# Spectral convolution and 3x3 convolution on an image batch: the mode-to-row transform in two pieces of 128 rows, spread over sixteen blocks

**Profile.** The page is one execution under the profiler, slowest core; times in us unless marked ns, Lnnn a source line. Parts: engine busy times, 40 slices in busy tenths (PEclk is TensorE's granted clock), DMA queues, the critical chain, the costliest instruction groups (busy, mean ns, idle before and its releaser), DMA issues.

```text
span 3314.9 us, 80733 instructions
## 1 busy us (share of the span) xinstructions
PE 2654.8 (80%) x29611; PEld 2219.4 (67%) x29611; DVE 2701.1 (81%) x3800; ACT 1791.2 (54%) x2339; POOL 1095.9 (33%) x821
## 2 busy tenths in 40 slices
PE   5999982333358997898899789879987997898999
PEld 2343342322348986896788589768967886897898
DVE  5778773222369997999899799979988997999999
ACT  4676751010145665566556566655655665566665
POOL 2443430000014432442444244334423442442444
PEclk9999996666769998999999899989989998999999
DMA  9999979999745644563656446555635654464555
GB/s 283 342 326 300 313 208 224 216 220 220 162 83 134 146 108 116 128 149 81 141 131 143 115 107 138 113 118 128 139 79 139 141 128 112 109 152 96 128 137 131
DMA packets 1222497, 529.15 MB, mean 160 GB/s; under 512 B 540120, under 2 KB 1211864, under 8 KB 1218136
## 3 DMA queue, kind: packets, MB, share of 16 engines
q1 hardware_dynamic: 1210420, 479.35, 62.5%
q10 hardware_dynamic: 10628, 37.75, 4.1%
q0 software_dynamic: 1184, 8.39, 0.6%
HBM read 370.25 MB, written 155.19 MB: 159 GB/s over the span
## 4 chain that ended last, share of the span: by engine, by line
DVE 42%; issue 13%; PE 7%; DMA 4%; ACT 3%; DVEq 2%; SPq 0%; ACTq 0%; POOLq 0%; POOL 0%
DVE b_vb L1189 9%; DVE b_zl L1194 7%; DVE b_vb L1190 6%; DVE b_ob L1212 5%; DVE b_ob L1207 4%; DMA b_xt<-x 4%; PE ps L839 4%; DVE b_ob L1208 4%; DVE b_th L1161 3%; PE ps L790 1%; PE ps L807 1%; ACT b_yb L962 1%; PE ps L813 1%; DVE b_xm L1067 1%; ACT b_oc L920 1%
## 5 line engine op out<-in xcount | busy, mean ns | idle before, releaser
L1304 POOL TENSOR_TENSOR b_vb<-b_yb 128x512 f32<-128x512 f32 x512 | 552.8, 1098 | 1699.2 <-ACT b_yb L962 1698.6
L969 ACT ACTIVATE b_zh<-b_vb 128x1024 f16<-128x1024 f32 x512 | 539.5, 1056 | 393.1 <-DVE b_vb L1190 301.9
L839 PE MATMUL ps<-b_wh,b_zh 128*128 128x192 f16 (+2 forms) x6080 | 634.0, 241 | 92.2 <-DVE b_ob L1212 86.1
L1194 DVE TENSOR_TENSOR b_zl<-b_vb,b_zh 128x1024 f16<-128x1024 f32 x512 | 627.1, 1234 | 22.6 <-ACT b_zh L969 21.5
L839 PE MATMUL ps<-b_wh,b_zl 128*128 128x192 f16 (+2 forms) x6080 | 628.6, 240 | 0.0
L839 PE MATMUL ps<-b_wl,b_zh 128*128 128x192 f16 (+2 forms) x6080 | 625.6, 239 | 0.0
L839 PEld LDWEIGHTS ps<-b_wh,b_zh 128*128 128x128 f16 x6080 | 496.9, 99 | 175.6 <-DVE b_ob L1212 99.1
L839 PEld LDWEIGHTS ps<-b_wh,b_zl 128*128 128x128 f16 x6080 | 501.7, 99 | 26.2
L839 PEld LDWEIGHTS ps<-b_wl,b_zh 128*128 128x128 f16 x6080 | 499.9, 99 | 25.3
L962 ACT ACTIVATE b_yb<-ps,b_sc 128x512 f32<-128x512 f32 x512 | 349.1, 688 | 246.8 <-PE ps L813 220.6
L1189 DVE TENSOR_TENSOR b_vb<-b_yb 128x256 f32<-128x256 f32 x512 | 364.6, 712 | 74.1 <-ACT b_yb L962 72.7
(11 more groups left out here) (162 smaller groups left out, 3099.4 us busy)
## 6 DMA issues: line engine op xcount, KB each, us to landing
room<-x SPq DMA_DIRECT2D x256, 512.0 KB, 5.7
b_xt<-x SPq DMA_DIRECT2D x256, 512.0 KB, 6.8
out<-b_ob SPq DMA_DIRECT2D x256, 512.0 KB
b_om<-modes_o ACTq DMA_DIRECT2D x32, 512.0 KB, 9.2
modes_o<-m_o ACTq DMA_DIRECT2D x64, 192.0 KB
modes_x<-a_xc POOLq DMA_DIRECT2D x8, 1024.0 KB, 5.9
room<-L_conv_w_pos_r SPq DMA_DIRECT2D x4, 2048.0 KB, 21.0
room<-L_conv_w_pos_i SPq DMA_DIRECT2D x4, 2048.0 KB, 29.0
```

The costliest lines, as they stand in the source:

```text
L839: last = nc.tensor.matmul(ps[:, CV + i, (row + q0) * C:(row + q1) * C], z[:, pair % RING, part, :], w[:, part, q0:q1, :].rearrange("p q o ...
L969: nc.scalar.activation(z_slot(zh, n), v_slot(n), ACT.Copy).then_inc(z_hi, 1)
L1194: v.tensor_tensor(z_slot(zl, n), v_slot(n), z_slot(zh, n), ALU.subtract).then_inc(z_lo, 1)
L1304: nc.gpsimd.tensor_tensor(vb[:, n % 4, :, 0:2, :], cols[:, :, :, 0:PH], cols[:, :, :, 1:1 + PH], ALU.subtract)\
```

**Starting point.**

| | us |
|---|---|
| median of 3 runs | 3321.66 (3318.91 to 3324.47) |
| the profiled execution, its time | 3316.61 |
| its span | 3314.9 |
| TensorE busy | 2654.8 (80%) |
| VectorE busy | 2701.1 (81%) |
| ScalarE busy | 1791.2 (54%) |
| GpSimd busy | 1095.9 (33%) |

**Reference program.**

```python
# x: (8, 256, 256, 64) float32; _gn is a group norm without affine, two channels per group
def _L0_conv_ref(u, w_pos_r, w_pos_i, w_neg_r, w_neg_i):
    u_ft = jnp.fft.rfft2(u, axes=(1, 2))
    w_pos = jax.lax.complex(w_pos_r, w_pos_i)
    w_neg = jax.lax.complex(w_neg_r, w_neg_i)
    top = _compl_mul2d(u_ft[:, :M1, :M2, :], w_pos)      # 32 x 32 modes, 64 -> 64 channels
    bot = _compl_mul2d(u_ft[:, h - M1:, :M2, :], w_neg)
    out_ft = jnp.zeros((b, h, wf, c), dtype=u_ft.dtype)
    out_ft = out_ft.at[:, :M1, :M2, :].set(top)
    out_ft = out_ft.at[:, h - M1:, :M2, :].set(bot)
    return jnp.fft.irfft2(out_ft, s=(h, w), axes=(1, 2)).astype(u.dtype)

x = x + _L0_conv_ref(_gn(x), L0_conv_w_pos_r, ...)
x = x + _L1_conv_ref(_gn(x), L1_conv_kernels, 0)         # 3x3, 64 -> 64 channels
```

**Modification.** The 256 rows are made in two pieces of 128: a bank now holds eight channels of 128 rows, and there are eight banks for a piece. `T_AT` sets one bank in each of sixteen blocks: blocks 0 to 7 of an image make the second piece of this image, blocks 17 to 24 the first piece of the next. Ahead of the first image only its first piece is made. TensorE reads the rows in `b_th` directly; the copies to `b_ts` and that buffer are gone. The load of the next image's modes moves from block 0 to block 8, and the scalar work that follows it moves to later blocks. The eight iterations of an image are written out; before, four of them were a loop.

```diff
+        NHB = 8
+        NTB = 2 * NHB
+        CT = C // (2 * NHB)
+        HH = H // 2
-        ts = sb("b_ts", [P, 4, RB, C], F32R)
-        T_AT = {(kk, i): [5 * kk + i + 1] for kk in range(BB - 1) for i in range(-1, NP)}
-        T_AT[BB - 2, NP - 1].append(NTB - 1)
+        TB0 = 6
+        t_slot = lambda bn, hf, q: q % TB0 if isinstance(bn, int) and bn == 0 and hf == 0 else q % 2
+        T_AT = {(n // BB, n % BB): (0, 1, n) for n in range(NHB)}
+        T_AT.update({((n + 17) // BB, (n + 17) % BB): (1, 0, n) for n in range(NHB)})
+        LOAD_XM, LOAD_OM, TURN, GROUP, NORMS, ROOTS, HIGH_W = (1, 1), (2, 0), ((2, 2), (2, 3)), (3, 2), (3, 3), (4, 0), (6, 1)
+        PIECES = ((2, 3), (3, 0), (3, 1), (3, 2), (3, 3), (4, 0), (6, 2), (6, 3))
...
-                for i in range(2):
+                for i in range(CT):
                     for half in range(2):
-                        c = 2 * q + i + half * (C // 2)
-                        last = nc.tensor.matmul(ps[64 * half:64 * half + 64, S0 + q % t_banks_of(bn), i * H:(i + 1) * H],
-                                                om[:, :, :, c].rearrange("p f y -> p (f y)"), con("eh"),
+                        c = CT * q + i + half * (C // 2)
+                        last = nc.tensor.matmul(ps[64 * half:64 * half + 64, S0 + t_slot(bn, hf, q), i * HH:(i + 1) * HH],
+                                                om[:, :, :, c].rearrange("p f y -> p (f y)"), con("eh")[:, hf * HH:(hf + 1) * HH],
                                                 start=True, stop=True)
...
-                pe.wait_ge(ts_ready, b * NB + it * BB + (n // 2 + 1) + GIVEN)
+                bank_of_image = 2 * BB * it + n
+                if bank_of_image % (NY // 2) == 0:
+                    pe.wait_ge(t_lo, b * NTB + (NHB + bank_of_image // (NY // 2) * NHB) + GIVEN)
...
-                                                ts[:, (n // 2) % 4, r:r + 2, :].rearrange("p r c -> p (r c)"), f[:, :],
+                                                th[:, r:r + 2, :].rearrange("p r c -> p (r c)"), f[:, :],
...
             def image(b, more=True):
-                body(b, 0, 0, more)
-                body(b, 1, 1, more)
-                body(b, 2, 2, more)
-                with pe.Fori(3, NIT - 1) as it:
-                    body(b, it)
-                body(b, NIT - 1, NIT - 1, more)
+                for it in range(NIT):
+                    body(b, it, it, more)
...
-            def t_high(bn, q):
-                if q == 0:
-                    act.wait_ge(ts_ready, bn * NB + GIVEN)
-                act.wait_ge(t_done, bn * NTB + (q + 1) + GIVEN)
+            def t_high(bn, hf, q):
+                if q == 0 and not (isinstance(bn, int) and bn == 0):
+                    act.wait_ge(y_done, (bn - 1) * NY + (hf + 1) * (NY // 2) + YG)
+                act.wait_ge(t_done, bn * NTB + (hf * NHB + q + 1) + GIVEN)
...
-            def rows(b, it, m):
-
-                act.wait_ge(y_done, b * NY + it * (2 * BB) + (2 * m + 2))
-                nc.scalar.activation(ts[:, m % 4, :, :], th[:, bass.ds(it * (BB * RB) + m * RB, RB), :].bitcast(F32), ACT.Copy)\
-                    .then_inc(ts_ready, 1)
...
-            def t_low(bn, q):
-                dve.wait_ge(t_hi, bn * NTB + (q + 1))
+            def t_low(bn, hf, q):
+                dve.wait_ge(t_hi, bn * NTB + (hf * NHB + q + 1))
+                rows = slice(hf * HH, (hf + 1) * HH)
                 for half in range(2):
-                    c = 2 * q + half * (C // 2)
+                    c = CT * q + half * (C // 2)
                     mine, other = slice(64 * half, 64 * half + 64), slice(64 * (1 - half), 64 * (1 - half) + 64)
-                    last = v.tensor_tensor(th[other, :, c:c + 2],
-                                           ps[mine, S0 + q % t_banks_of(bn), :].rearrange("p (c h) -> p h c", c=2),
-                                           th[mine, :, c:c + 2].bitcast(F32), ALU.subtract)
+                    last = v.tensor_tensor(th[other, rows, c:c + CT],
+                                           ps[mine, S0 + t_slot(bn, hf, q), :].rearrange("p (c h) -> p h c", c=CT),
+                                           th[mine, rows, c:c + CT].bitcast(F32), ALU.subtract)
...
-            for q in range(NTB):
-                t_bank(0, q)
+            for q in range(NHB):
+                t_bank(0, 0, q)
```

More of the change, by code:

```diff
@@ L657, in phase_b @@
     NOT = NKY // 8
-    NTB = C // 4
+    NHB = 8
+    NTB = 2 * NHB
+    CT = C // (2 * NHB)
+    HH = H // 2
     NF = 3
@@ L698, in phase_b @@
         rstd_ready, scale_ready, wh_ready, wl_ready = map(sem, ("rstd_ready", "scale_ready", "wh_ready", "wl_ready"))
-        t_done, t_hi, t_lo, ts_ready = map(sem, ("t_done", "t_hi", "t_lo", "ts_ready"))
+        t_done, t_hi, t_lo = map(sem, ("t_done", "t_hi", "t_lo"))
         y_done, y_evac, v_sum, v_diff = map(sem, ("y_done", "y_evac", "v_sum", "v_diff"))
@@ L713, in phase_b @@
         y_order = lambda last: [[n for n in (2 * kk + 3, 2 * kk + 4) if not (last and n >= 2 * BB)] for kk in range(BB)]
-        t_banks_of = lambda bn: 6 if isinstance(bn, int) and bn == 0 else 2
-        T_AT = {(kk, i): [5 * kk + i + 1] for kk in range(BB - 1) for i in range(-1, NP)}
-        T_AT[BB - 2, NP - 1].append(NTB - 1)
+        TB0 = 6
[4 more added lines that the diff above has]
+        PIECES = ((2, 3), (3, 0), (3, 1), (3, 2), (3, 3), (4, 0), (6, 2), (6, 3))
         @block.sync
@@ L778, in norm_sums, with t_bank @@
                 nc.tensor.matmul(ps[:, S0 + 1, 0:C], ones[:, :], diag[:, :], start=True, stop=True).then_inc(mrow_done, 1)
-            def t_bank(bn, q):
-                if q == 0:
+            def t_bank(bn, hf, q):
+                if hf == 0 and q == 0:
                     pe.wait_ge(om_fixed, bn + 1)
                     pe.wait_ge(fro_ready, bn + 1)
-                if q >= t_banks_of(bn):
-                    pe.wait_ge(t_lo, bn * NTB + (q - t_banks_of(bn) + 1) + GIVEN)
-                for i in range(2):
+                first = isinstance(bn, int) and bn == 0 and hf == 0
+                if first and q >= TB0:
+                    pe.wait_ge(t_lo, q - TB0 + 1 + GIVEN)
+                if not first and (hf == 1 or q >= 2):
+                    pe.wait_ge(t_lo, bn * NTB + (hf * NHB + q - 1) + GIVEN)
+                for i in range(CT):
                     for half in range(2):
-                        c = 2 * q + i + half * (C // 2)
-                        last = nc.tensor.matmul(ps[64 * half:64 * half + 64, S0 + q % t_banks_of(bn), i * H:(i + 1) * H],
-                                                om[:, :, :, c].rearrange("p f y -> p (f y)"), con("eh"),
+                        c = CT * q + i + half * (C // 2)
+                        last = nc.tensor.matmul(ps[64 * half:64 * half + 64, S0 + t_slot(bn, hf, q), i * HH:(i + 1) * HH],
+                                                om[:, :, :, c].rearrange("p f y -> p (f y)"), con("eh")[:, hf * HH:(hf + 1) * HH],
                                                 start=True, stop=True)
@@ L810, in y_bank @@
                 for k in range(2):
-                    r = (n % 2) * 4 + 2 * k
+                    r = 4 * bank_of_image + 2 * k
                     for f in (fi_hi, fi_lo):
                         last = nc.tensor.matmul(ps[:, bank, k * W:(k + 1) * W],
-                                                ts[:, (n // 2) % 4, r:r + 2, :].rearrange("p r c -> p (r c)"), f[:, :],
+                                                th[:, r:r + 2, :].rearrange("p r c -> p (r c)"), f[:, :],
                                                 start=False, stop=(f is fi_lo and k == 1), skip_group_check=True)
@@ L857, in body @@
                         if i == 1:
[L858 to L861, removed]
+                            if at in TURN:
+                                for q in range(NOT // 2):
+                                    turn_modes(b + 1, NOT // 2 * TURN.index(at) + q)
+                            if at == GROUP:
                                 group_sums(b + 1)
-                            if at == (2, 1):
+                            if at == NORMS:
                                 norm_sums(b + 1)
[L865 to L870, removed]
-            def image(b, more=True):
-                body(b, 0, 0, more)
-                body(b, 1, 1, more)
-                body(b, 2, 2, more)
-                with pe.Fori(3, NIT - 1) as it:
-                    body(b, it)
-                body(b, NIT - 1, NIT - 1, more)
+                            ahead, hf, q = T_AT.get((number, kk), (2, 0, 0))
+                            if ahead == 0 or ahead == 1 and more:
+                                t_bank(b + ahead, hf, q)
+                        if last and more and kk == BB - 1:
+                            for n in {1: (0, 1), 2: (2,)}.get(i, ()):
+                                y_bank(b + 1, 0, n)
+            def image(b, more=True):
+                for it in range(NIT):
```

(68 more changed lines are left out.)

**Forecast.** Inside an image VectorE and TensorE were both taken as full, VectorE setting the pace by a hair. From 3322 us, minus 88 at seven changes of image, plus 26 on TensorE: about 3260 us, 8 times in 10 within 3200 to 3312.

**After the run.** The edit hardly moved the run time (+0.31%).

The changed kernel takes 3330.47 us (median of 20 runs, 3320.3 to 3341.63), the kernel before 3321.11 us in the same series (3315.5 to 3329.68): 9.4 us more, a ratio of 1.0031, with a 95% interval of 1.0021 to 1.0041. It is slower, by a little, where a gain of about 60 us was forecast.

What follows compares the result with a forecast made beforehand.

Steps and rivals of the forecast that it cites:

- That x load has a head start.: At block 8, the moved mode load may stall an x load anew, but less, as that load starts earlier; no size given.
- What it takes from the path is the round trips and the collision: At seven changes of image, two-PSUM-bank round trips and colliding loads go: 12 to 13 of 19.9 us back, about 88 us.
- the 19.9 us of idle time: VectorE's idle time at the change of image, in the 120 us from 1530: 4.4, 13.5 and 2.0 us together.
- 26 us are lost: On TensorE, twice the matmuls of half width: 1.5 us a bank for 1.16, 0.2 us on the path for 128 banks.
- The strongest way to the other side: TensorE limits all sixteen blocks at 2.1 us a bank: 122 us more, time 3356 us; any slower result had chance 0.10.

**Why the prediction was wrong.**

In this part "block n" is the stretch of VectorE's work from one combination of products to the next, 32 in an image. All block sums were worked out from the traces.

**The main cause.** The forecast counted on getting back the time that is lost where the load of the next image's modes leaves together with a load of x. The change moved that collision and did not remove it. It used to cost VectorE 9.8 us of idle time in block 1 of six images (58.9 us with the 0.1 of image 0). After the change it costs 8.7 us in block 9 of the same six images, and 9.0 us in image 0, which had none before: 61.2 us. That it is this collision is shown by two edits that take it away. With the mode load issued one block later the changed kernel took 3263.9 us, and with each x load put ahead of the store before it 3275.9 us, for 3330.5. Either gives 55 to 67 us, six or seven times the loss that was measured.

Why the kernel became slower at all, by 9.4 us, can be summed in the two traces from the first mode load to the last combination, 2400.8 us before and 2408.9 after. The start up to the first combination gives 11.1 us back, image 0 costs 12.3 more, images 1 to 6 give 0.8 back each, and the last image costs 11.9 more. The start and the last image cancel; what stays is image 0, and 8.8 of its 12.3 us are the new stall.

With the schedule of the change alone (mode load and scalar work moved, loops written out, the banks left where they were) the kernel took 3341.1 us, 20 us more than before. The schedule is what costs, and the rest of the change gives about 11 us back. But only about 6 of the 20 us are the collision; the others are open, see below.

**"That x load has a head start."** This is the step that failed. The prediction expected a smaller stall at the new place, as the x load of block 8 would leave well before the modes, and gave it no term in its sum. In image 2 (1657 us) both leave within 0.05 us. SyncE issues in order, a store stands ahead of the load, and the store waits for VectorE's last combination; the load left 5.5 us after TensorE was done with the buffer. The start of the two transfers could have been read from the trace of the kernel before: there too they left within 0.4 us of one another, at 1580.2 and 1580.6. Given a head start of 6.6 us, by putting each x load ahead of the store before it, the stall was gone and the kernel took 3275.9 us, which is inside the range that was forecast. So the mechanism that the prediction had in mind is right, and its premise was not. The Trainium skill says, in "DMA: Bandwidth & Descriptors", section "Issuing engines are not separate DMA queues", that transfers started by different engines end up on the same 16 DMA engines and interleave. By that rule the trace agrees: the x load, whose halves of 512 KB have a median of 6.9 us to landing, took 17.75 us beside 2 MB from another queue.

**"What it takes from the path is the round trips and the collision": 12 to 13 us per change of image.** As the price of both together this was not far off: 9.8 us were the collision, and the round trips were the small part. In the kernel before, VectorE waited for ScalarE's half of a bank 14.1 us in all, 2.0 per change of image. VectorE's waits from 990 us on:

```profile
DVE b_th L1161 <- ACT b_th L941: 14.1, 22, 1.1
```

In blocks 27 to 29, where 13 of the 16 banks were made, VectorE was idle for 0.3, 0.4 and 0.9 us; TensorE waited there, VectorE hardly did. The rest of the 19.9 us of idle time that the prediction counted at a change of image is mainly idle time in blocks 30 and 31, where the scales and weights are switched and which the prediction rightly kept: blocks 29 to 31 lost 7.5 us before and 6.3 after. Also, the collision could be taken away six times at most, not seven, as image 0 had none. With the schedule held equal, spreading the banks and reading in place took an image from 302.4 us to 299.6: blocks 27 to 31 became 24 us shorter, and the sixteen blocks that got a bank 22 us longer. VectorE was near its limit at both places, and work moved from one full stretch to another costs about what it cost.

**"26 us are lost" on TensorE.** Not found. With twice as many matmuls of half the width, the 96 banks from 1400 us on take TensorE 113.2 us for 112.7, or 1.2 us a bank where 1.5 was estimated, and in the blocks that make one VectorE is idle for 0.1 us. The strongest way to the other side, TensorE as the limit at 2.1 us a bank and a time of 3356 us, is refuted by the same numbers. The time did end on that side of the kernel before, but not for that reason.

**The ends.** Eight banks fewer ahead of the first image: from the first mode load to the first combination it takes 73.6 us for 84.7, 11 us less. The last image makes eight banks that it did not make: 235.3 us for 223.4, 12 us more. The two cancel; the prediction had neither.

**What stays open.** With the schedule alone each of images 1 to 6 took another 2.0 us and image 0 another 10.7 us, 8.4 of them idle time in block 9. In that one trace the blocks that make banks (27 to 31) are idle for about 1.4 us more per image than before, although the scalar work that stood there is partly gone; which of the moved pieces does it was not tried. Nor is it shown what spreading the banks is worth without any collision. With the mode load one block later in both kernels the changed one is 16.5 us faster, but there the kernel before keeps a stall of 4.2 us in block 3 of six images and 3.9 us in image 0. The late start of the changed kernel's profiled execution (first mode load at 917.1 us, for 908.2 before) is taken as scatter: the traces of the four other kernels, with the same code up to there, have it at 909.2, 909.5, 912.4 and 912.8.

**What to carry to other kernels.**

Before moving a bulk load, look at what else leaves in the same microsecond, at the old place and the new, and at which deadline that other load has; a fixed order in a queue can bind the start of a load to an unrelated store. Idle time next to a piece of work is not idle time because of it: cut the stretch block by block on the engine that sets the pace and see where the gaps really lie. Work that is spread out to hide its latency gains little if the limiting engine was full while it was done in one piece. And a load moved away from one collision can land in another, so all loads near the new place have to be looked at.

**What the runs showed of the hardware.**

VectorE's sums of two SBUF operands (L1189, L1190 before; L1167, L1168 after) take 0.42 us or up to 1.5 us, by what GpSimd does at that moment. VectorE in the changed kernel, 1488 to 1500 us, and then GpSimd (start us, us, what; in brackets the idle time before and who ended it):

```profile
1492.39 0.42 DVE L1167 TENSOR_TENSOR b_vb<-b_yb 128x256 f32<-128x256 f32 x1
1492.72 1.51 DVE L1168 TENSOR_TENSOR b_vb<-b_yb 128x256 f32<-128x256 f32 x1
...
1495.15 0.42 DVE L1168 TENSOR_TENSOR b_vb<-b_yb 128x256 f32<-128x256 f32 x1
```

```profile
1492.49 1.46 POOL L1274 TENSOR_TENSOR b_m<-b_m,b_mrow 128x512 f32<-128x512 f32 x1 [0.69 <-ACT b_m L969]
```

The slow sum starts while GpSimd's instruction runs and ends 0.28 us after it (1494.23 for 1493.95). Over the whole trace of the changed kernel it is the same: of the 1024 sums 489 overlap no GpSimd instruction, and none of those takes more than 0.43 us; all 183 that take over 1 us overlap one. This is why a bank cost more in one place than in another. With the change's schedule and no banks there, a block took 7.2 us, of which 2.4 were sums. With a bank, 1.38 us more of VectorE's subtractions, blocks 0 to 6 took 8.6 us with 2.2 of sums, and blocks 17 to 23 took 9.1 us with 2.75 of sums. The Trainium skill states it in "SBUF — State Buffer", section "Who interferes with whom": a VectorE instruction with two SBUF inputs contends with a GpSimd instruction that reads SBUF. The trace agrees. Over the whole kernel it comes out even: the two sums together are busy for 652.3 us before and 652.7 us after.

Twice as many matmuls of half the width, into the same bank from two halves of the columns, cost TensorE no more time: 113.2 us for 112.7 over 96 banks (128x128 and 128x256 in the rows of the profile), while its weight loads, which run beside the matmuls, rose from 67.6 to 94.9 us.
